# Warm-up products on four column tiles of 256 columns, and the linear terms of groups 0 and 1 all on TensorE

**Profiler page.** The page is one execution under the profiler, slowest core; times in us unless marked ns, Lnnn a source line. Parts: engine busy times, 40 slices in busy tenths (PEclk is TensorE's granted clock), DMA queues, the critical chain, the costliest instruction groups (busy, mean ns, idle before and its releaser), DMA issues.

```text
span 839.3 us, 47834 instructions
## 1 busy us (share of the span) xinstructions
PE 789.5 (94%) x18732; PEld 572.7 (68%) x18732; DVE 675.8 (81%) x2767; ACT 493.7 (59%) x1350; POOL 263.9 (31%) x434
## 2 busy tenths in 40 slices
PE   4978799999999999999999999999999988999996
PEld 2545467777777777777778777777764557877762
DVE  2889888999999999999989999999953257767557
ACT  1688665667676666667667666767666232222215
POOL 1002224344425334443534434352544510000000
PEclk9999999999999999999999999999999999999899
DMA  5944011111111111111111111111121121110145
GB/s 174 352 160 158 20 38 36 25 47 36 48 24 48 38 33 45 38 41 29 50 36 34 47 29 45 35 49 31 29 85 40 39 75 35 36 40 27 39 164 201
DMA packets 51380, 53.62 MB, mean 64 GB/s; under 512 B 10508, under 2 KB 36108, under 8 KB 50700
## 3 DMA queue, kind: packets, MB, share of 16 engines
q1 hardware_dynamic: 51212, 51.03, 20.1%
HBM read 34.21 MB, written 12.58 MB: 56 GB/s over the span
## 4 chain that ended last, share of the span: by engine, by line
PE 81%; DVE 7%; DMA 4%; issue 3%; ACT 2%; SPq 2%; DVEq 0%; POOL 0%; POOLq 0%; ACTq 0%
PE PS L1131 73%; DMA big<-in_w_T 3%; PE PS L1276 2%; PE PS L1330 2%; PE PS L1226 2%; PE PS L1247 1%; PE PS L1355 1%; DMA W_c<-in_coupling_T 1%; ACT wo L535 1%; DVE big L774 1%; DMA x_tok<-in_x 1%; DVE big L1120 1%; DVE big L1112 1%; DVE z L926 0%; DVE row_max L1040 0%
## 5 line engine op out<-in xcount | busy, mean ns | idle before, releaser
L1131 PE MATMUL PS<-W_c,tanhT 128*32 128x128 f32 x8192 | 274.3, 275 | 23.7 <-DMA W_c<-in_coupling_T 12.5
L1131 PEld LDWEIGHTS PS<-W_c,tanhT 128*32 128x32 f32 x8192 | 222.3, 110 | 50.7 <-ACT tanhT L694 31.1
L1131 PE MATMUL PS<-W_x,arena 128*32 128x256 f32 (+1 forms) x3088 | 210.4, 381 | 1.5 <-ACT arena L617 1.4
L694 ACT ACTIVATE tanhT<-qT 128x64 f32<-128x64 f32 x510 | 102.2, 247 | 169.4 <-DVE qT L932 167.3
L1131 PEld LDWEIGHTS PS<-W_x,arena 128*32 128x32 f32 (+1 forms) x3088 | 97.7, 110 | 43.8 <-issue 2.5
L449 POOL TENSOR_TENSOR small<-small,minus_half 128x16 f32<-128x16 f32 x32 | 96.8, 3026 | 3.6 <-POOL small L445 2.0
L932 DVE STREAM_TRANSPOSE qT<-z 128x64 f32<-128x64 f32 x384 | 69.7, 219 | 0.0
L1131 PE MATMUL PS<-wo,r1T 128*32 128x512 bf16 x1024 | 67.2, 379 | 1.1 <-DVE x L958 0.7
L1131 PE MATMUL PS<-wo,W_c 128*128 128x256 f32 x256 | 67.3, 422 | 0.3 <-issue 0.3
L1131 PE MATMUL PS<-wo,arena 128*32 128x512 bf16 x1024 | 66.7, 379 | 0.0
L878 DVE SCALAR_TENSOR_TENSOR cubic<-sq,z 128x128 f32<-128x128 f32 x192 | 54.5, 284 | 12.4 <-ACT sq L528 12.2
(11 more groups left out here) (150 smaller groups left out, 1377.1 us busy)
## 6 DMA issues: line engine op xcount, KB each, us to landing
big<-in_w_T SPq DMA_DIRECT2D x2, 4096.0 KB, 18.1
arena<-in_x SPq DMA_DIRECT2D x64, 64.0 KB, 2.0
q_tok<-q_ring SPq DMA_DIRECT2D x256, 16.0 KB, 1.8
x_tok<-in_x SPq DMA_DIRECT2D x64, 64.0 KB, 2.0
x_dram<-x SPq DMA_DIRECT2D x64, 64.0 KB, 1.7
v_dram<-v_tok SPq DMA_DIRECT2D x64, 64.0 KB, 1.6
W_x<-v_dram SPq DMA_DIRECT2D x64, 64.0 KB, 2.2
big<-x_dram SPq DMA_DIRECT2D x2, 2048.0 KB, 11.9
```

The source lines that it names most:

```text
L694: nc.scalar.activation(tanhT[:, half(i)], qT[:, half(i)], ACT.Tanh, scale=(IN_SCALE[1:] + [1.0])[stage]).then_inc(S["tanh_ready"], 1)
L1131: return nc.tensor.matmul(o, a, b, start=start, stop=stop)
```

**Timings so far.**

| | us |
|---|---|
| median of three runs (lowest, highest) | 838.77 (837.62, 840.17) |
| the profiled execution, its span | 841.3, 839.3 |
| TensorE busy | 789.5 (94% of the span) |
| VectorE busy | 675.8 (81%) |
| ScalarE busy | 493.7 (59%) |
| chain that ended last: TensorE, VectorE, DMA | 81%, 7%, 4% |

**Task.**

```python
def _derivative(q, p, drive, coupling, bias):
    i_couple = jnp.tanh(q) @ coupling.T
    dq = q - q ** 3 / 3.0 - p + drive + i_couple + bias
    dp = EPSILON * (q + ALPHA - BETA * p)
    return (dq, dp)

def _rk4_step(q, p, drive, coupling, bias):
    dq1, dp1 = _derivative(q, p, drive, coupling, bias)
    dq2, dp2 = _derivative(q + 0.5 * DT * dq1, p + 0.5 * DT * dp1, drive, coupling, bias)
    ...
def scan_fn(carry, drive):          # 64 steps, each needs the one before
    q, p = carry
    q, p = _rk4_step(q, p, drive, coupling, bias)
    return ((q, p), q)
```

**Patch.** The warm-up product of 128 output rows by 512 columns becomes four products, one to each tile of 32 output rows, of 256 columns. In groups 0 and 1 the linear terms are added by TensorE in all 16 slots, so `rest` is not computed there; the counts of later groups start two groups later.

```diff
+        LINEAR_ALL = 2
+
+        def linear_on_pe(kind, s):
+            return kind < LINEAR_ALL or s in LINEAR_ON_PE
...
             of_slots = [r for r in range(SLOTS) if r not in LINEAR_ON_PE]
-            return n * len(of_slots) + sum(r < s for r in of_slots)
+            if isinstance(n, int) and n < LINEAR_ALL:
+                return 0
+            return (n - LINEAR_ALL) * len(of_slots) + sum(r < s for r in of_slots)
...
-                    if s in LINEAR_ON_PE:
+                    if linear_on_pe(kind, s):
                         return
                     linear, name = ((v1, "v1_ready"), (lin2, "lin2_ready"), (lin3, "lin3_ready"), (lin4, "lin4_ready"))[stage]
...
                 def new_state(s):
                     t, stage = divmod(s, STAGES)
-                    if s in LINEAR_ON_PE:
+                    if linear_on_pe(kind, s):
                         wait(dve, "cubic_ready", slot_of(n, s + 1))
...
             def keep_warm():
 
-                mm(PS[:, 7, :], ident[:, :], W_c[:, 0, :], True, True)
+                for cols in COLUMNS:
+                    mm(PS[cols, 7, 0:2 * P], ident[:, cols], W_c[:, 0, 0:2 * P], True, True)
...
                 def couple(s):
                     t, stage = divmod(s, STAGES)
-                    if s in LINEAR_ON_PE:
+                    if linear_on_pe(kind, s):
```

More of the change, by code:

```diff
@@ L457, in beside_update @@
                         return
-                    if stage < 2 and s not in LINEAR_ON_PE:
+                    if stage < 2 and not linear_on_pe(kind, s):
                         wait(pool, "rest_ready", rests_of(n, s + 1))
@@ L1191, in couple @@
                             m = mm(ic[B * j:B * j + B, :], tanhT[:, B * c:B * c + B], W_c[:, c, NJ * j:NJ * j + NJ],
-                                   c == 0 and s not in LINEAR_ON_PE, c == KC - 1)
+                                   c == 0 and not linear_on_pe(kind, s), c == KC - 1)
                     m.then_inc(S["ic_ready"], 1)
```

**Effect.** About level: a run takes 0.43% less time than it did.

The changed kernel took 835.5 us (median of 20 runs, 833.82 to 842.66), the kernel before 839.88 us in its 20 runs beside it. The ratio is 0.9957 with a 95% interval of 0.9939 to 0.9975, or 3.6 us less of 839.9 us (2.1 to 5.1 us). The profiled execution took 837.31 us, with a span of 835.5 us.

A forecast was written before the change was run, and what follows sets the result against it. TensorE was taken to bound slots 0 to 5, then ScalarE with the load of w2, VectorE from 58 us, TensorE from 97 us. Warm-up 1.2 us plus linear terms 0.7 us gave 1.9 us: 836.9 us, range 835.2 to 838.6 us.

The forecast's parts named there:

- The early slots bring nothing: Slots 0 to 5: each some 0.2 us shorter, all lost because ScalarE only waits longer for the load of w2.
- The price of a warm-up: Each new warm-up product on TensorE: eight passes at 0.068 us, about 0.55 us instead of 1.13 us.
- Slots 31 to 34: Where TensorE is the chain, the lighter warm-up was to save 0.2, 0.35, 0.2 and 0.5 us, together 1.2 us.
- The linear terms: `rest` taken from VectorE in slots 17, 25, 27 and 31 was to save 0.2 to 0.3 us each, 0.7 us.
- fits in ahead of the tanh: The linear terms TensorE takes over were to fit in ahead of the tanh it waits for anyway.
- The later groups carry it to the end: Later groups, bound by TensorE, were to carry the 1.9 us sum to the end.
- The way to a slower time: TensorE at half clock from 44 to 57 us into group 1: some 1 us more in about six slots, 843 us; slower 0.06.
- From 58 us on the chain on VectorE: VectorE was to bound the kernel from 58 us on, and TensorE again from 97 us.

**Why the prediction was right and where it failed.**

The range held the time, but in part by luck: 836.9 us were forecast, 835.2 to 838.6 us, and 835.5 us came, near the lower end; a gain of 1.9 us was forecast and 3.6 us came. The likeliest outcome, within 0.3% of before, had been given a chance of 0.64 and did not come: the measured ratio of 0.9957 (0.9939 to 0.9975) is 0.43% faster, which had 0.30. Only part of the 3.6 us came the way that was argued.

The main causes of the measured outcome are two, and the runs can't tell which is the larger. One is shorter slots (a slot is one coupling and what goes with it), with some 2.3 us: in the traces the recurrence is 2.57 us shorter, 0.22 us of which lie in a slot that only the one profile before had longer, and the changed kernel, with 46 padding instructions that put TensorE's later work back to its old place in blocks of 256, took 0.9973 of the time before (0.995 to 0.9997). The other is the new place of TensorE's instructions in those blocks. By difference it gives the remaining 1.3 us; the kernel before, moved to that place by padding alone, took 0.997 (0.9948 to 0.9993), or 2.5 us less. Each of these figures is uncertain by about 2 us.

- **The early slots bring nothing: right.** Slots 3 to 5 fell from 2.28 us to some 2.08 us, and ScalarE then waited for the weights, 0.85 us for w1 and 1.90 us for w2 against none for w1 and 1.89 us for w2 before. Such waits differ between executions: for w2 it was 0.70 to 2.71 us in eight of ten profiles and none in the other two. With the old warm-up in slots 0 to 14 and the lighter one later, slots 31 to 34 were as short (8.72 us against 8.67 us).
- **The price of a warm-up: about right.** 0.55 us were forecast, 0.61 us measured, against 1.13 us.
- **Slots 31 to 34: the right mechanism, mis-sized.** Forecast were 0.2, 0.35, 0.2 and 0.5 us for the warm-up; with the lighter warm-up alone they were 0.34, 0.42, 0.21 and 0.72 us, 1.69 us instead of 1.2 us. The first and the last term were too small.
- **The linear terms: mis-sized, and failed in slot 17.** 0.7 us were forecast for slots 17, 25, 27 and 31. Up to slot 35 the linear terms alone gave 0.31 us: 0.20 us in slot 25, 0.07 us in slot 27, nothing in slot 31, where the old warm-up stood in the way (beside the lighter one it was 0.06 us). In slot 17 the step "fits in ahead of the tanh" failed: TensorE was in a product of 1.10 us for the conditioning until the tanh was there, so the linear terms came at 59.50 us and delayed the coupling by 0.24 us, and the 0.25 us that VectorE saved paid for it. Not foreseen was slot 42, which is 0.35 us shorter in all four kernels with these linear terms on TensorE and in none of the others; what ends there was not found.
- **"The later groups carry it to the end" is the step that failed.** It took all behind slot 34 as unchanged, since its work is. But the change adds 467 instructions to TensorE, and in the attention stage, behind the recurrence, TensorE stops for 0.9 to 2.3 us at some of the places where a block of 256 instructions ends, when the packet with the next block comes late. In ten profiles 37 of 42 such stops had the clock at half for a few microseconds at or just behind them. Where the blocks end depends on how many instructions came before. The lighter warm-up alone, 8 places further than before, won 1.84 us in the recurrence and nothing in all (1.0001); the linear terms alone, 203 places further, made the kernel slower (1.0029).
- **The way to a slower time, a clock that falls at 44 to 57 us:** in the changed kernel's profile the clock stayed at 1.00 there. It did fall at 47.6 us in the profile of the lighter warm-up with 204 padding instructions, in 2.12 us without a product, and one coupling took 1.94 us instead of 1.08 us; that kernel still took only 0.9956 of the time before. In two profiles, both with the lighter warm-up and without the linear terms, it fell to half at 88 us and made slots 28 to 30 longer by 0.5 to 0.6 us. In one of these, with the lighter warm-up from slot 28 on alone, TensorE's products of the 31 us up to the fall were those of the kernel before, so the lighter warm-up is not shown as the cause.
- **From 58 us on the chain on VectorE: not all the way.** From 66.4 to 72.7 us it lay on TensorE, before as after; the sum doesn't rest on that.

What stays open is how much one place costs, stop by stop. In the profiles the stops over 1 us come to 7.5 us before and 7.4 us after, so their sum doesn't tell these two apart. The clock at the stops does: it was at half for 17 us of the attention stage before and for 14 us after. It differs from run to run (0.985 to 0.995 as the mean of a run of the changed kernel, whose time falls by some 0.7 us for each 0.001, by a straight line through its 20 runs), and why it stays up at some stops was not tried.

**What to carry to other kernels.**

A change that adds or removes instructions early moves all later ones of that engine in their blocks of 256, and can win or lose as much far behind it as where it acts: here 8 instructions in an idle gap cost 0.3% (0.1 to 0.5%). The sign of such a stop in a trace is idle time that no other engine ends, in the middle of a row of equal products, with one packet of instructions moved meanwhile. So before a part of a change of that size is believed, compare the traces at landmarks, and move the old kernel to the new one's place by padding an idle gap, or the new one back. And what ends a wait decides what a saving is worth: a slot made shorter ahead of a fixed load wins nothing, and work that is taken over by another engine is free only where that engine really stands idle.

**What the runs showed of the hardware.**

- TensorE can stop where a block of 256 of its instructions ends. In ten profiles there are, from 20 us on, 46 stops of over 0.9 us, up to 2.3 us, that no other engine ends, and counted in the traces all 46 come at the same number in a block (193). Each ended 2.1 to 2.8 us after the start of one packet of instructions of 16 KB.
- Whether a border is a stop hangs on the packet and not only on the products there. In the kernel before, four borders inside rows of 64 x 33 products (1.14 us a row undisturbed) passed without a stop, with the packet started 2.4 to 7.0 us ahead; at the four stops it had started 0.2 to 0.5 us ahead. Stops also came in couplings and in longer products (1.96 us in a coupling, 1.89 us in a 128 x 256 product).
- At 37 of 42 stops in the attention stage the granted clock fell to 0.50, the 1.2 GHz level. At the stop at 707.7 us of the kernel before it fell only after TensorE had run again for over 1 us, and stayed there for over 3 us; at others it fell within the stop.
- Eight product instructions in fp32 on four column tiles of 32, with 256 columns, took 0.61 us, and two on the full 128 rows with 512 columns took 1.13 us.
